# Attention woven into a feed-forward network: the value matmuls of each step issued one step later

## What was changed

The value matmuls of a step are put one slot later in `PVAT` (two slots after the step instead of one, and three instead of two for the first chunk of a unit). The slot in which a block of queries is complete is now read from that list, for the start of the FFN's first part and for an assertion on the order of loads.

```diff
-            PVAT = [[] for _ in range(NS + 4)]
+            PVAT = [[] for _ in range(NS + 5)]
             for n, (u, kc) in enumerate(SLOT):
-                PVAT[n + 2 if kc == 0 else n + 1].append(n)
+                PVAT[n + 3 if kc == 0 else n + 2].append(n)
             NA = max(i for i, x in enumerate(PVAT) if x) + 1
...
-                A0 = slot_base(4 * G) + 1
+
+                ROWEND = [next(n for n in range(NA) if G * r + G - 1 in last_units(n)) for r in range(NJ)]
+                A0 = ROWEND[3] + 1
...
-                        assert done >= slot_base(G * (x[2].r0 + x[3] + 1))
+                        assert done >= ROWEND[x[2].r0 + x[3]]
```

## The computation

```python
att = jnp.einsum('bhqd,bhkd->bhqk', q, k) / math.sqrt(D)
att = jnp.where(causal[None, None], att, -jnp.inf)
att = SOFT_CAP * jnp.tanh(att / SOFT_CAP)        # SOFT_CAP = 50
att = jax.nn.softmax(att, axis=-1)
y = jnp.einsum('bhqk,bhkd->bhqd', att, v)
...
x = x + y.reshape(b, t, c) @ Wo.T + bo
h = silu(gate(ln(x))) * up(ln(x));  x = x + down(h)   # each with adapters
```

## Where the time went without the edit

| | before |
|---|---|
| time, median of 3 runs | 3636.29 us (3632.26 to 3666.72) |
| the profiled execution's own time | 3628.57 us |
| its span, slowest core | 3627.0 us |
| spans of the 8 cores | 3614.5 to 3627.0 us |
| PE busy | 3379.6 us, 93% |
| ScalarE (ACT) busy | 1613.1 us, 44% |
| VectorE (DVE) busy | 1039.8 us, 29% |
| first to last value matmul | 590.9 to 2577.6 us |

### Profiler output for the unedited kernel

One profiled execution on the slowest core, in us unless ns is written; L12 is line 12 of the kernel. 1 busy time (PEld: TensorE's weight loads), 2 busy tenths in 40 slices (PEclk: granted clock), 3 DMA queues, 4 the chain that ended last, 5 costly groups with the idle time before them and its releaser, 6 DMA issues.

```text
span 3627.0 us, 59262 instructions; the slowest of 8 cores (3614.5 to 3627.0 us)
## 1 busy us (share of the span) xinstructions
PE 3379.6 (93%) x19348; PEld 1637.1 (45%) x19348; DVE 1039.8 (29%) x2161; ACT 1613.1 (44%) x3401; POOL 302.2 (8%) x596
## 2 busy tenths in 40 slices
PE   5999996888999999977999999988889999999999
PEld 2444443444444444434444444444444444444444
DVE  4778874243222111123111110123331111110001
ACT  4655544766666666646666666656220000000000
POOL 2100000000010011100101001100000000000000
PEclk9999996599999999989999999999899999999999
DMA  9422113374666768764777777875554444445664
GB/s 211 132 89 80 69 42 90 107 135 86 122 116 110 120 125 162 142 143 103 111 112 117 111 126 136 147 165 130 127 126 74 75 77 79 80 75 114 122 122 93
DMA packets 117858, 408.06 MB, mean 113 GB/s; under 512 B 13504, under 2 KB 22208, under 8 KB 109376
## 3 DMA queue, kind: packets, MB, share of 16 engines
q0 software_dynamic: 70848, 264.02, 45.3%
q1 hardware_dynamic: 46720, 140.24, 11.7%
HBM read 617.86 MB, written 50.33 MB: 184 GB/s over the span
## 4 chain that ended last, share of the span: by engine, by line
PE 73%; DMA 3%; DVE 3%; issue 3%; ACT 2%; SPq 0%; ACTq 0%; DVEq 0%; POOLq 0%
PE pb L966 33%; PE pb L999 16%; PE pb L1278 8%; PE pb L1262 5%; PE pb L900 5%; PE pb L971 2%; DMA xr<-bo 2%; ACT qe L1190 2%; DVE fst L772 1%; PE pb L981 1%; PE pb L936 1%; DVE hm L760 1%; PE pb L1272 1%; DMA out<-xr 1%; DMA idf<-idf_in 0%
## 5 line engine op out<-in xcount | busy, mean ns | idle before, releaser
L966 PE MATMUL pb<-ln2f,ring 128*128 128x512 bf16 x4128 | 992.8, 379 | 3.3 <-DVE wT L829 3.3
L1180 ACT ACTIVATE qe<-pb 128x512 f32<-128x512 f32 x1088 | 650.7, 598 | 715.2 <-PE pb L1262 696.7
L1190 ACT ACTIVATE qe<-qe 128x512 bf16<-128x512 f32 x1088 | 677.8, 623 | 20.1 <-DVE qe L1211 20.1
L966 PEld LDWEIGHTS pb<-ln2f,ring 128*128 128x128 bf16 x4128 | 383.2, 98 | 385.5 <-issue 5.2
L1278 PE MATMUL pb<-vt,qe 128*128 128x129 bf16 x4352 | 440.3, 229 | 118.2 <-ACT qe L1190 86.8
L1278 PEld LDWEIGHTS pb<-vt,qe 128*128 128x128 bf16 x4352 | 306.5, 101 | 468.1 <-issue 375.1
L1262 PE MATMUL pb<-qe,kf 128*128 128x512 bf16 x1088 | 439.9, 408 | 16.8 <-DVE vsb L1241 7.8
L842 DVE SCALAR_TENSOR_TENSOR sg<-tg,pb 128x512 f32<-128x512 f32 x172 | 118.4, 688 | 859.6 <-ACT tg L734 859.6
L734 ACT ACTIVATE tg<-pb 128x512 f32<-128x512 f32 x172 | 102.2, 594 | 581.3 <-PE pb L971 581.3
L999 PE MATMUL pb<-ring,hm 128*128 128x512 bf16 x1376 | 338.4, 379 | 0.0
L966 PE MATMUL pb<-hm,ring 128*128 128x512 bf16 x1376 | 311.0, 379 | 0.9 <-DVE wT L829 0.9
(11 more groups left out here) (127 smaller groups left out, 2607.5 us busy)
## 6 DMA issues: line engine op xcount, KB each, us to landing
ring<-wgu POOLq DMA_DIRECT2D x258, 544.0 KB, 5.7
ring<-wd POOLq DMA_DIRECT2D x132, 512.0 KB, 6.5
xb<-xp SPq DMA_DIRECT2D x32, 1088.0 KB, 5.7
ring<-wo POOLq DMA_DIRECT2D x64, 512.0 KB, 6.6
hm<-xp SPq DMA_DIRECT2D x16, 1024.0 KB, 15.1
x1d<-hm SPq DMA_DIRECT2D x16, 1024.0 KB, 9.9
wqb<-wq POOLq DMA_DIRECT2D x16, 512.0 KB, 18.7
qT<-qout SPq DMA_DIRECT2D x16, 512.0 KB, 2.6
```

Source lines behind the costliest of these rows:

```text
L966: t.matmul(wide(pb[bank][:, 0:512]), w[:, c * 128:(c + 1) * 128], pt.rhs(c), start=(c == 0), stop=False)
L1180: a.activation(tsb[n % 3], pb[SBK[n % 2]][:, 0:512], ACT.Tanh, scale=SCALE_IN).then_inc(tnh, 1)
L1190: a.activation(esb[n % 6], tsb[n % 3], ACT.Exp, scale=50.0).then_inc(ex, 1)
```

## On the chip

New time over old: 0.976, so faster.

The changed kernel takes 3551.39 us (median of four runs: 3548.11, 3549.87, 3552.91 and 3699.5) against 3637.8 us for the kernel before (median of four): ratio 0.976, 95% interval 0.974 to 0.978.

What follows compares the result with a forecast made beforehand. PE was taken to set the time in the woven stretch, losing time to waits for exp ahead of the values. Gains of 70 + 12 - 2 = 80 us gave 3556 us, range 3515 to 3612.

Steps and rivals of the forecast that it cites:

- The price of a hidden gap: Weight loads of the values, woven stretch: an idle of 0.52 us costs 0.23, and 0.29 is hidden behind the score matmul.
- the short gaps: The other 446 gaps before the values' weight loads: cost 83 us, of which a slot's delay gives back about 70.
- The 12 us from the runs of attention without FFN work: Attention steps without FFN work between them: only the last step of each run gains, some 12 us in all.
- the extra steps: One more step by itself before the weaving and one behind it: a cost of about 2 us.
- The rival of the forecast: Gaps are ScalarE's pace, not latency; PE meets the same wait a slot later: 3638 us, no change; within 1%: 0.14.

## Looking back

### Why the prediction was right

The forecast was 3556 us, faster by 80 us, from waits of TensorE for the exp. Measured were 3551.4 us, faster by 86.

**Main cause.** In the kernel before, TensorE stood still ahead of the value matmuls until the exp of one slot earlier was done. That exp was queued on ScalarE behind the tanh of a score that TensorE had just issued. The chain of score, tanh and exp took 1.76 us, a slot with four FFN matmuls only 1.31 us. The change gives the exp a whole slot more, and the gate and down passes of the FFN woven with attention got 71.5 us shorter. That it is this chain is shown by a kernel that left every matmul where it was and only ran ScalarE's exp before its tanh: it took 3532.2 us, and its four passes had the lengths of the changed kernel within 0.5 us. Doing both took at most 1.4 us more off one of these passes, and one more slot at most 1.5 us.

**The price of a hidden gap was right, and the amount in part by luck: 70 us forecast, 71.5 measured.** The rows gave 278.7 us of idle time before the weight loads of the values, and only 50.9 us before the matmuls. The forecast took 0.29 us of each gap as hidden behind the score matmul that was still running. That made the short gaps worth 83 us, of which it took about 70 and gave no reason for the 13. The idle time before these weight loads in the four passes (first gate, first down, second gate, second down) of the kernel before, on core 4:

```profile
  issue: 55.3, 120
  issue: 31.7, 65
  issue: 59.9, 125
  issue: 32.4, 64
```

By the forecast's rule the first gate pass loses 55.3 - 120 x 0.29 = 20.5 us; it became 21.6 us shorter. The three others lose 12.9, 23.7 and 13.8 us by the rule; 13.2, 23.5 and 13.2 were measured. So the rule gives 71 us for the four passes, and the gaps outside them brought nothing: that the 13 us left out were about these is luck. The Trainium skill says on its page "Perfetto Trace Analysis", section "Tensor Engine Instruction (MATMUL, LD_WEIGHTS)", that the profiler does not observe the end of a matmul but estimates it from its size. The trace agrees: by the matmul rows the two passes had 7 and 5 us of idle time, and they lost 21 and 13 us.

**The 12 us from the runs of attention without FFN work did not come.** The forecast placed most of the 50.9 us of visible waits for an exp in these runs and gave the last step of each run back. Parts 1 to 3, where the runs lie, changed by +3.9, -3.2 and -1.9 us, and the end by +1.5. The short waits did go: on core 4, 46.8 us of waits for an exp in 53 places became 39.3 us in 3. But in these runs ScalarE sets the time, 1.21 us a step, and TensorE now meets that at the scores: 15.2 us of them waiting for a tanh in 25 places, against 0.5 us in one. The waits for an exp that are left are long, 17.97, 17.32 and 4.01 us, and the two longest are not ScalarE's pace. In the second, an exp waits 19.27 us for VectorE's causal mask (L1213), which stands behind 16 additions of the FFN (L760) that wait for a load:

```profile
1545.26 9.72 DVE L760 TENSOR_TENSOR hm<-hm,xr 128x512 f32<-128x512 f32 x16 [20.49 <-DMA xr<-bo]
1554.89 1.30 DVE L1213 TENSOR_TENSOR qe<-qe,cmsk 128x512 f32<-128x512 f32 x2
1555.74 0.63 ACT L1192 ACTIVATE qe<-qe 128x512 bf16<-128x512 f32 x1 [19.27 <-DVE qe L1213]
1556.51 0.59 PE L1280 MATMUL pb<-vt,qe 128*128 128x129 bf16 x4 [17.32 <-ACT qe L1192]
```

In the kernel before, on the same core, these additions waited 14.58 us and TensorE 11.05 us. No run moved that load, so what it costs a part is not shown. ScalarE also stops for the norm of each of the three parts. ScalarE's timeline of the changed kernel in part 2, and the score of TensorE that ends it:

```profile
1628.27 0.62 ACT L1192 ACTIVATE qe<-qe 128x512 bf16<-128x512 f32 x1
1630.98 1.28 ACT L706 ACT_TABLE_LOAD   x1 [2.08 <-DVE fmv L775]
1632.27 0.30 ACT L706 ACTIVATE fsd<-fmv,cvr 128x4 f32<-128x4 f32 x1
1632.59 1.28 ACT L1182 ACT_TABLE_LOAD   x1
1633.88 0.60 ACT L1182 ACTIVATE qe<-pb 128x512 f32<-128x512 f32 x1
```

```profile
1634.62 0.58 PE L1264 MATMUL pb<-qe,kf 128*128 128x512 bf16 x1 [4.99 <-ACT qe L1182]
```

For 5.6 us (1628.27 to 1633.88) no new attention step starts on ScalarE: it waits for VectorE's statistics, loads a table for the square root, and loads the old one back. TensorE idles 4.99 us. A slot's delay, 1.21 us in such a run, is short against these stops.

**What the forecast had left out** is the start: attention by itself became 6.8 us shorter, where two us of loss were expected from the extra steps. On core 4 the mean granted clock there rose from 0.60 (590 to 716 us) to 0.70 (590 to 711 us), and it rose on the other cores too; which of the two is the cause of the other was not tried. With it the stages add up to 78 us, close to the 80 of the forecast because this gain stands where the 12 us are missing: that, too, is luck. The slowest cores of the profiled runs differ by 75.6 us. The 86 us between the medians of the timed runs are some 10 us more, mostly because the profiled execution of the kernel before, 3628.57 us, was 9 us faster than its median.

**The rival of the forecast** was that the gaps are ScalarE's pace, met again one slot later. It falls by the result, and by a kernel that made ScalarE's pair of tanh and exp faster (1.01 us instead of 1.21) in the order of before: it took 3623.75 us against 3636.52, and its first gate pass stayed at 465.1 us.

### What to carry to other kernels

Read the idle time of the weight loads, not only that of the matmuls: a wait hidden behind a running matmul shows there, and its price is the gap less the part that the running matmul hides (here 0.29 us, from a step with a gap and one without). When a consumer waits for an engine that is idle a third of the time, follow the order of work on that engine: an instruction whose input is long ready may stand behind one that waits. It was so twice here: an exp behind a tanh on ScalarE, and a mask behind additions on VectorE that waited for a load. Then either the consumer can be moved later, or the ready one moved ahead; here the second moves two lines, and with it the kernel took 3532.2 us against 3551.4.

### What the runs showed of the hardware

A ScalarE instruction that waits for the one just ahead of it loses the overlap with it. With three tanh buffers a tanh starts 0.72 us after the start of an exp whose record is 0.62 us long; with four, it starts 0.52 us after it. A tanh and an exp of 128x512 take 1.21 us and 1.01 us so. The Trainium skill gives on its page "ScalarE: Activation LUTs", section "What ACT_TABLE_LOAD costs", an overlap of about 93 ns between instructions that follow each other directly. The trace agrees, with 0.10 to 0.11 us where there is no wait, and shows that a wait on the instruction just ahead takes it away.
